# Weights for the end of the attention at other steps, and three query stripes moved into sequence 1's own steps

**Trace summary.** How to read it: one execution, slowest core, us unless ns; L and a number is a source line. 1 busy time by engine, 2 the same in 40 slices (tenths; PEclk the granted TensorE clock), 3 DMA queues, 4 the chain that set the end, 5 groups by cost and what they waited for, 6 DMA issues and landing times.

```text
span 2325.5 us, 64844 instructions; the slowest of 8 cores (2310.3 to 2325.5 us)
## 1 busy us (share of the span) xinstructions
PE 2168.3 (93%) x25336; PEld 1177.4 (51%) x25336; DVE 1079.3 (46%) x1632; ACT 1416.4 (61%) x1808; POOL 714.1 (31%) x588
## 2 busy tenths in 40 slices
PE   2899999999889999999997999999999799999998
PEld 1466665665444444444444666666555344444443
DVE  5555555654336542433433455555433653343353
ACT  4499998998744443223211999999998554332321
POOL 2555555563212211311226222222210221132122
PEclk9999999999999999999998999999999999999999
DMA  9510113336537640211285111110235673022122
GB/s 226 115 26 19 34 28 78 88 87 143 137 94 189 194 120 31 73 46 46 59 168 116 21 21 28 21 28 12 77 86 185 171 181 116 1 73 68 28 86 82
DMA packets 199143, 197.74 MB, mean 85 GB/s; under 512 B 146753, under 2 KB 156481, under 8 KB 198594
## 3 DMA queue, kind: packets, MB, share of 16 engines
q1 hardware_dynamic: 184786, 159.51, 25.4%
q0 software_dynamic: 13584, 33.57, 8.3%
q10 hardware_dynamic: 480, 0.53, 0.1%
HBM read 128.80 MB, written 50.07 MB: 77 GB/s over the span
## 4 chain that ended last, share of the span: by engine, by line
PE 81%; DVE 5%; issue 3%; DMA 3%; ACT 3%; SPq 3%; POOL 2%; ACTq 0%; DVEq 0%; POOLq 0%
PE ps L396 81%; ACT R L1029 2%; SPq L945 1%; DMA D<-D 1%; DMA R<-x 1%; POOL R L514 1%; SPq L736 1%; DVE nst_b L415 1%; DVE nst_b L416 1%; DMA vpscr<-R 0%; DVE R L1354 0%; DMA sm<-sm 0%; DVE R L1293 0%; POOL R L578 0%; ACT R L1060 0%
## 5 line engine op out<-in xcount | busy, mean ns | idle before, releaser
L396 PE MATMUL ps<-R 64*64 64x512 bf16 (+2 forms) x15456 | 1558.0, 379 | 52.9 <-ACT R L1029 9.7
L1029 ACT ACTIVATE R<-ps 128x1024 bf16<-128x1024 f32 x1024 | 1004.0, 1023 | 145.5 <-PE ps L396 128.2
L396 PEld LDWEIGHTS ps<-R 64*64 64x64 bf16 (+2 forms) x15456 | 732.5, 105 | 697.7 <-issue 213.6
L396 PE MATMUL ps<-R,WQK 64*64 64x512 bf16 (+1 forms) x4032 | 375.2, 386 | 21.9 <-DVE R L1200 12.3
L396 PE MATMUL ps<-WVO,R 64*64 64x256 bf16 (+3 forms) x4368 | 298.5, 298 | 53.2 <-DMA R<-R 46.2
L514 POOL TENSOR_TENSOR R<-R 128x512 bf16<-128x512 f32 x128 | 180.8, 1432 | 451.3 <-DVE R L1163 451.3
L427 ACT ACTIVATE nst_m<-nst_m,sm 128x1 f32<-128x1 f32 x128 | 37.3, 292 | 394.9 <-DVE nst_m L421 394.7
L396 PEld LDWEIGHTS ps<-WVO,R 64*64 64x64 bf16 (+1 forms) x4368 | 180.0, 106 | 155.7 <-issue 74.0
L396 PE MATMUL ps<-R,D 128*128 128x512 bf16 x1024 | 237.0, 385 | 23.0 <-DMA D<-D 13.7
L396 PEld LDWEIGHTS ps<-R,WQK 64*64 64x64 bf16 (+1 forms) x4032 | 162.4, 108 | 128.4 <-issue 38.1
L1215 DVE RECIPROCAL D<-D 128x512 f32<-128x512 f32 x62 | 207.7, 3350 | 5.1
(11 more groups left out here) (111 smaller groups left out, 1287.1 us busy)
## 6 DMA issues: line engine op xcount, KB each, us to landing
R<-x SPq DMA_DIRECT2D x54, 512.0 KB, 5.1
xscr<-R SPq DMA_DIRECT2D x32, 512.0 KB, 3.0
R<-xscr SPq DMA_DIRECT2D x24, 512.0 KB, 4.4
out<-R SPq DMA_DIRECT2D x24, 512.0 KB, 3.4
R<-R SPq DMA_DIRECT2D x256, 32.0 KB, 2.0
WQK<-x SPq DMA_DIRECT2D x10, 512.0 KB, 3.8
x1scr<-WQK SPq DMA_DIRECT2D x10, 512.0 KB, 4.8
R<-x1scr SPq DMA_DIRECT2D x10, 512.0 KB, 4.7
```

What stands on the lines that cost most here:

```text
L396: return t.matmul(out, lhsT, rhs, start=start, stop=stop, skip_group_check=True, **kw)
L1029: sc.activation(out=P(n * 16 + kt), in_=PS[kt % 2][:, :], func=AF.Exp, scale=0.125).then_inc(ex.sem, ex.up((seq, n, kt)))
```

**Timings so far.**

| what | value |
|---|---|
| median of 3 runs | 2332.6 us (2326.88 to 2572.44) |
| profiled execution | 2327.07 us, span 2325.5 us |
| spans of the cores | 2310.3 to 2325.5 us |
| TensorE busy | 2168.3 us, 93% of the span |
| ScalarE busy | 1416.4 us, 61% |
| VectorE busy | 1079.3 us, 46% |
| GpSimd busy | 714.1 us, 31% |
| moved by DMA | 197.74 MB, mean 85 GB/s |
| R<-R, 32 KB, four per roped unit | 256 issues, 2.0 us to landing |

**Computes.**

```python
x = x + attn_a(layernorm(x))      # (16, 2048, 1024), 16 heads of 64, rope on q and k, softmax, out projection w_o
x = x + ffn(layernorm(x))         # complex 512x512 map from tensor-train factors
x = x + attn_b(layernorm(x))      # one head of 1024: softmax(mask * (q k^T) / 32) v, then Wproj
x = x + ffn(layernorm(x))

def attn_a(x):
    q, k = rope((x @ w_q.T).reshape(b, s, 16, 64)), rope((x @ w_k.T).reshape(b, s, 16, 64))
    v = (x @ w_v.T).reshape(b, s, 16, 64)
    att = softmax(einsum('bqhd,bkhd->bhqk', q, k) / 8)
    return einsum('bhqk,bkhd->bqhd', att, v).reshape(b, s, 1024) @ w_o.T
```

**Patch.** Value weights of a group go to one of two places in turn, so a group's load waits only for the group two before it. All weight loads hang on a table of steps and are issued after the step's eighth scores. The "a" units' weights (bqT) are loaded once, five of them at their final place and three copied there, where before every tile was loaded twice. The "w" units' weights (bvT) wait for a unit of an earlier step. In sequence 1 the query stripes 1 to 3 of a group are projected in that group's own steps 0 to 2, so only five rope units stand ahead of step 0 in place of eight, and steps 24 to 26 get one unit each where they had none. Scores wait for the ropes of the four key stripes one at a time.

```diff
@@ -60,23 +60,43 @@
...
-        pre = [("v", 0, m) for m in range(8)] + [("k", 0, s) for s in range(4)] + [("q", 0, s) for s in range(4)]
+        pre = [("v", 0, m) for m in range(8)] + [("k", 0, s) for s in range(4)] + [("q", 0, 0)]
+    kq = []
+    for g in range(4):
+        if seq == 0:
+            kq += [("k", g + 1, s) for s in range(4)] + [("q", g + 1, s) for s in range(4)] if g < 3 else []
+            continue
+        kq += [("q", g, s) for s in (1, 2, 3)]
+        if g < 3:
+            kq += [("k", g + 1, 0), ("k", g + 1, 1), ("k", g + 1, 2), ("q", g + 1, 0), ("k", g + 1, 3)]
     steps = []
     late = [("a", i, 0) for i in range(8)] + [("u", 0, 0)] + [("w", i, 0) for i in range(7)]
     for n in range(NSTEP):
-        g, j = n // 8, n % 8
-        us = []
-        if g < 3:
-            us = [("k" if j < 4 else "q", g + 1, j % 4), ("v", g + 1, j)]
+        us = [kq[n]] if n < len(kq) else []
+        if n < 24:
+            us.append(("v", n // 8 + 1, n % 8))
         elif seq == 0:
             us = [late[2 * (n - 24)], late[2 * (n - 24) + 1]]
-        elif seq == 1 and n >= 27:
+        elif n >= 27:
             us = [("o", 2 * (n - 27) + w, 0) for w in range(2)]
         steps.append(us)
     return pre, steps
 EARLY = [0, 10]
+KQ_AT = [{4: ("k", 2), 9: ("q", 2), 12: ("k", 3), 17: ("q", 3)},
+         {1: ("k", 1), 3: ("q", 1), 9: ("k", 2), 11: ("q", 2), 17: ("k", 3), 19: ("q", 3)}]
+V_AT = {2: 2, 10: 3}
+BK_AT = {5: (0,), 6: (1,), 7: (2,), 8: (3,), 13: (6,), 14: (7,), 18: (4,), 19: (5,)}
+BQ_AT = {16: (0,), 20: (1,), 21: (2,), 24: (5,), 25: (6, 7)}
+BV_AT = {24: (0,), 26: (1,), 27: (2,), 28: (3,), 29: (4,), 30: (5, 6), 31: (7,)}
+WP_AT = {25: (0, 1), 26: (2, 3, 4), 27: (5, 6, 7)}
+WO_AT = [{28: (0, 1), 29: (2, 3), 30: (4, 5), 31: (6, 7)}, {24: (0, 1, 2), 25: (3, 4, 5), 26: (6, 7)}]
...
@@ -84,8 +104,8 @@
            11: "SAAAA", 12: "SAAA", 13: "SAFFA", 14: "SAFF", 15: "SFAFF", 16: "SAAF", 17: "SAAAA"},
     "two": {2: "SAFFF", 3: "SFFFF", 4: "SFFFA", 5: "SAFFA", 6: "SAFFF", 7: "SAAFA", 8: "SAAA", 9: "SAAFF",
             10: "SAAFF", 11: "SAAFF", 12: "SAAFF", 13: "SAAFF", 14: "SAFFF", 15: "SAFFF", 16: "SAAAAA", 17: "SAAAA"},
-    "none": {2: "SA", 3: "S", 4: "SAA", 5: "SAAA", 6: "SA", 7: "SAAA", 8: "SA", 9: "SAAAA", 10: "SAAA", 11: "SA",
-             12: "SAAA", 13: "SA", 14: "SAAA", 15: "SA", 16: "SA", 17: "SAAAA"},
+    "r": {2: "SAFFF", 3: "SFFF", 4: "SFFA", 5: "SAFFA", 6: "SAFA", 7: "SAFFA", 8: "SAFA", 9: "SAFFA", 10: "SAAA",
+          11: "SAAAA", 12: "SAAA", 13: "SAA", 14: "SA", 15: "SA", 16: "SAA", 17: "SAAAA"},
 }
@@ -214,13 +234,20 @@
...
         bqrep, bkrep, bvrep = (R3[:, i * 1024:(i + 1) * 1024] for i in range(3))
-        def wslot(u):
-            return WQK[:, u % 4 * 1024:u % 4 * 1024 + 1024]
+        def bqtile(et):
+            if et == 0:
+                return Db[:, 2048:3072]
+            return WQK[:, (et - 1) * 1024:et * 1024] if et < 3 else R0[:, et * 1024:(et + 1) * 1024]
+        def bvtile(et):
+            o = (et + 2) % 4 * 1024
+            return WQK[:, o:o + 1024]
         def bkc(c):
             if c < 6:
-                return WVO[:, (c if c < 4 else c + 2) * 1024:(c if c < 4 else c + 2) * 1024 + 1024]
+                return WVO[:, c * 1024:c * 1024 + 1024]
             return R2[:, 14336 + (c - 6) * 1024:15360 + (c - 6) * 1024]
         def xo(t):
...
@@ -240,7 +267,9 @@
         sinT = R7[:, 2048:4096]
         wkb = WQK[:, 0:2048]
         wqb = WQK[:, 2048:4096]
-        wvb = WVO[:, 4096:6144]
+        def wvb(gr):
+            return WVO[:, 4096 + gr % 2 * 2048:6144 + gr % 2 * 2048]
         xhT2 = [Db[:, 0:1024], Db[:, 1024:2048]]
         xh2 = Db[:, 2048:3072]
...
@@ -520,17 +550,18 @@
                 r_add.sem, r_add.up((seq, i)))
             g.wait_ge(r_add.sem, r_add.at((seq, i)))
-        def pool_next_block(g, seq, i):
-            kind, gr, st = units[seq][i][2]
-            if st == (7 if kind == "v" else 3) and gr < 3:
-                g.wait_ge(un.sem, un.at((seq, i)))
-                if kind == "v":
-                    g.dma_start(out=wvb, in_=wv_d[gr + 1]).then_inc(wv_ld.sem, wv_ld.up((seq, gr + 1)))
-                elif kind == "k":
-                    g.dma_start(out=wkb, in_=wk_d[gr + 1]).then_inc(wk_ld.sem, wk_ld.up((seq, gr + 1)))
-                else:
-                    g.dma_start(out=wqb, in_=wq_d[gr + 1]).then_inc(wq_ld.sem, wq_ld.up((seq, gr + 1)))
+        def pool_block(g, seq, kind, gr):
+            if kind == "v":
+                if gr >= 2:
+                    g.wait_ge(un.sem, un.at((seq, uindex[seq][("v", gr - 2, 7)])))
+                g.dma_start(out=wvb(gr), in_=wv_d[gr]).then_inc(wv_ld[gr % 2].sem, wv_ld[gr % 2].up((seq, gr)))
+                return
+            g.wait_ge(un.sem, un.at((seq, uindex[seq][(kind, gr - 1, 3)])))
+            if kind == "k":
+                g.dma_start(out=wkb, in_=wk_d[gr]).then_inc(wk_ld.sem, wk_ld.up((seq, gr)))
+            else:
+                g.dma_start(out=wqb, in_=wq_d[gr]).then_inc(wq_ld.sem, wq_ld.up((seq, gr)))
 ...
@@ -560,14 +591,24 @@
             g.tensor_copy(out=o0, in_=acc).then_inc(fw.sem, fw.up((ci, "out")))
             g.wait_ge(fw.sem, fw.at((ci, "out")))
-        def pool_weight_tile(g, u):
-            if u < 4:
-                g.wait_ge(un.sem, un.at((0, uindex[0][("k" if u < 2 else "q", 3, 3)])))
+        def pool_bq_tile(g, et):
+            if et in (1, 2):
+                g.wait_ge(un.sem, un.at((0, uindex[0][("k", 3, 3)])))
+            elif et >= 3:
+                g.wait_ge(un.sem, un.at((0, uindex[0][("v", 3, 7)])))
+            g.dma_start(out=bqtile(et), in_=bqT_d[et]).then_inc(bq_ld[et].sem, bq_ld[et].up(et))
+        def pool_bv_tile(g, et):
+            if et < 2:
+                g.wait_ge(un.sem, un.at((0, uindex[0][("q", 3, 3)])))
+            elif et < 4:
+                g.wait_ge(un.sem, un.at((0, uindex[0][("a", et - 1, 0)])))
+                g.wait_ge(bq_mv.sem, bq_mv.at(2))
             else:
-                g.wait_ge(un.sem, un.at((0, uindex[0][("a" if u < 12 else "w", (u - 4) % 8, 0)])))
-            src = bqT_d[u] if u < 8 else bvT_d[u - 8]
-            g.dma_start(out=wslot(u), in_=src).then_inc(wst_ld[u % 4].sem, wst_ld[u % 4].up(u))
+                g.wait_ge(un.sem, un.at((0, uindex[0][("w", et - 4, 0)])))
+            g.dma_start(out=bvtile(et), in_=bvT_d[et]).then_inc(bv_ld[et % 4].sem, bv_ld[et % 4].up(et))
         def pool_first_norm(g, i):
...
-        def pool_late_loads(g, seq, n):
+        def pool_loads(g, seq, n):
             g.wait_ge(sc_m.sem, sc_m.at((seq, n, 7)))
-            if seq == 0 and n < 28:
-                if n == 24:
-                    g.wait_ge(un.sem, un.at((0, uindex[0][("v", 3, 7)])))
-                for c in (2 * (n - 24), 2 * (n - 24) + 1):
+            if n in KQ_AT[seq]:
+                pool_block(g, seq, *KQ_AT[seq][n])
+            if n in V_AT:
+                pool_block(g, seq, "v", V_AT[n])
+            if seq == 0:
+                for c in BK_AT.get(n, ()):
+                    if c == 4:
+                        g.wait_ge(un.sem, un.at((0, uindex[0][("v", 2, 7)])))
+                    g.dma_start(out=bkc(c), in_=bkT_d[:, c * 1024:(c + 1) * 1024]).then_inc(
+                        wab_ld[0].sem, wab_ld[0].up(c))
+                for et in BQ_AT.get(n, ()):
+                    pool_bq_tile(g, et)
+                for c in WP_AT.get(n, ()):
                     g.dma_start(out=R0[:, 8192 + c * 1024:9216 + c * 1024],
                                 in_=wp_d[:, c * 1024:(c + 1) * 1024]).then_inc(wab_ld[1].sem, wab_ld[1].up(c))
-            elif seq == 0:
+                for et in BV_AT.get(n, ()):
+                    pool_bv_tile(g, et)
+            if n in WO_AT[seq]:
+                if n == 24:
+                    g.wait_ge(un.sem, un.at((1, uindex[1][("v", 3, 7)])))
                 if n == 28:
                     g.wait_ge(un.sem, un.at((0, uindex[0][("u", 0, 0)])))
-                for c in (2 * (n - 28), 2 * (n - 28) + 1):
+                for c in WO_AT[seq][n]:
                     g.dma_start(out=WVO[:, c * 1024:(c + 1) * 1024],
-                                in_=wo_d[:, c * 1024:(c + 1) * 1024]).then_inc(wo_ld.sem, wo_ld.up((0, c)))
-            elif n < 27:
-                if n == 24:
-                    g.wait_ge(un.sem, un.at((1, uindex[1][("v", 3, 7)])))
-                for c in ((0, 1, 2), (3, 4, 5), (6, 7))[n - 24]:
-                    g.dma_start(out=WVO[:, c * 1024:(c + 1) * 1024],
-                                in_=wo_d[:, c * 1024:(c + 1) * 1024]).then_inc(wo_ld.sem, wo_ld.up((1, c)))
-            elif n < 31:
+                                in_=wo_d[:, c * 1024:(c + 1) * 1024]).then_inc(wo_ld.sem, wo_ld.up((seq, c)))
+            if seq == 1 and 27 <= n < 31:
+                if n == 27:
+                    g.wait_ge(un.sem, un.at((1, uindex[1][("q", 3, 3)])))
                 src, w = ((vpscr, 1), (ascr, 0))[(n - 27) // 2]
```

(102 more changed lines are left out.)

**After the run.** The kernel now needs 0.5% less time.

The changed kernel takes 2319.07 us, median of 16 runs, beside 2328.07 us of the kernel before, also of 16. The ratio is 0.995 with a 95% interval of 0.9932 to 0.9969: faster by about 11.6 us (0.005 x 2328), less than 2% but clear of zero. The profiled execution took 2322.34 us with spans of 2290.1 to 2320.1 us; the mean over its eight cores is 2302.1 us, against 2317.4 us before, so a mean core gained 15.3 us. The interval of the ratio goes from 7.2 to 15.8 us, and the mean core's gain lies inside it.

The account below looks back on a forecast made before the run. The prediction took the attention stages as bound by TensorE, with ScalarE's exponentials close behind. Its terms, 12.3 + 7.3 + 1.5 - 1 = 20 us gained from 2332.6 us, led to a stated 2311 us, range 2299 to 2325.

Parts of the forecast that it names:

- Two idles at the end of sequence 0's attention: End of sequence 0's attention: TensorE idles of 6.21 and 6.12 us behind GpSimd's wait counted as gone, 12.3 us gained.
- Sequence 1 starts after five rope units in place of eight: Start of sequence 1's attention: step 0, which waited 8.08 us for the eighth rope unit's eviction, gains 7.3 us.
- The three rope units in steps 24 to 26 of sequence 1: Sequence 1, steps 24 to 26, where ScalarE was busy 19.93 of 20 us: 1 us charged for all three units.
- Value weights in two places and loads at other steps: Attention steps: two places alone remove almost no idle; with loads moved away from step 24, 1.5 us allowed.
- The forecast way to a slower time: GpSimd's new wait and moved loads delay norm or rope; four steps stall 6 us each, 2338 or 2350 us; slower 0.03.

**Why the prediction was right in its range and too large in its middle.**

The prediction was 2311 us, range 2299 to 2325, from a counted gain of 20 us (20.1 by its terms; 2332.6 less 20 is 2312.6, not 2311). Measured were 2319.07 us beside 2328.07: a gain of 9 us between the medians and 11.6 us by the ratio, about half of what was counted. That the time came within 8 us of the forecast is in part luck: 2332.6 us was the median of three executions, 4.5 us above that of 16, and a term that was too small made up for a part of those that were too large. The main cause of the gain is one wait in GpSimd's program order: with only the weights of the "w" units asked for at their old steps, so that GpSimd waits for an unfinished unit again, the last four steps of sequence 0's attention went from 76.5 to 88.0 us and the mean span from 2302.1 to 2316.2 us. The main cause of what is missing is in steps 0 to 23 of sequence 0, which became 6.8 us longer (400.5 to 407.3 us) where 1.5 us less was counted: idles of TensorE beside a late packet of instructions rose there from 0.9 to 4.9 us a core.

- **Two idles at the end of sequence 0's attention are gone: 12.3 us.** GpSimd stood for a weight load's place and held the norm, the next load of x and so an eviction back. Right in mechanism, too small in size: the last four steps gave 16.9 us, of which 11.5 were lost again with that wait put back. The two idles were the visible part. Behind each of them TensorE also ran at 1.2 GHz for a while (14.5 us in these four steps before, none after, granted clock 0.89 and then 1.00). The Trainium skill, "TensorE: Matmul & The Clock Gate", section "HAM oscillation — how this bites in real kernels", says that an array that waits goes back to the low clock and starts its next work cold; the trace agrees. The other 5.4 us did not come back with the wait; they may belong to the bytes that are no longer loaded there, which was argued and not shown.
- **Sequence 1 starts after five rope units in place of eight: 7.3 us.** Right: 7.1 us, and 6.6 us were lost again with eight units ahead.
- **The three rope units in steps 24 to 26 of sequence 1, which had none, cost 1 us.** Too low: 2.3 us. Full steps of sequence 1 had ScalarE busy 96% of the time, and from that it was read that ScalarE sets the length of these steps. A step without such units took 15.2 us, a full one 16.1 to 16.4, one with a rope unit alone 15.8 to 16.2 in the mean of the cores. So one unit already costs most of what a full set costs; that TensorE's order of work sets the length then was not shown.
- **Value weights in two places and loads at other steps: 1.5 us gained.** This is the step that failed; it was an allowance with no row behind it. Steps 4, 8 and 16 did become shorter (by 1.0, 0.8 and 2.6 us). But one load now runs where a packet with TensorE's next instructions is due: steps 9 and 10 took 37.4 us in place of 32.4, and with that one load moved by a step they took 32.4 again, for 2.0 us more in step 8. Steps 18 and 21 grew by 2.1 and 1.1 us; on some cores each has an idle of the same kind (0.9 to 1.8 us), and in step 18 the load of group 3's query weights also delayed the next load of x. No run took steps 18 and 21 apart. And group 1's value weights, asked for at 40 us in place of 88, ran among the loads and transposes of x that feed the first units: step 0 ended 2.5 us later, and 2.1 us of that was gone when this load alone was put back. In step 0 itself, which takes 21.3 us for 18.9, a wait of 3.3 us for a bank came up, while the scores no longer wait for the last rope's copy ahead of it; with the load put back the two nearly cancel (step 0 ended at 119.8 us, 119.4 before).
- **The metric.** The sum was made for one core, and the mean core gained 15.3 us between the two profiled executions, the slowest of eight 9 to 11.6 us over many. That the slowest core gains less is not shown: the interval of the ratio, 7.2 to 15.8 us, holds both, and the slowest core's distance from the mean of its cores was much the same, 12.8 us after and 13.7 before.

The forecast way to a slower time was that moved loads delay norm or rope and cost stalls of 6 us each. It came true in kind, in two ways and at a smaller size. At the end of step 9 TensorE stood for 2.0 to 4.5 us, through the instruction packet and not through norm or rope. In step 18 it was the norm: VectorE waited 2.4 to 4.7 us for x behind the weights, where it had waited up to 0.5 us, and TensorE on six cores 0.9 to 1.9 us for the eviction behind it.

The Trainium skill, "Runtime: NRT & Kernel Launch", section "Instruction fetch mechanics", says that an engine's instructions are refilled in blocks of 16 KiB through a DMA queue of its own, at a cost that is mostly hidden. The size agrees (213 packets, 3.49 MB). The cost was hidden in most steps; in step 9 it was not, 4.45 us on the slowest core, and over sequence 0's attention such idles came to 10.2 us a core. There the measurement decides.

**What to carry to other kernels.**

Before a load is put into an engine's queue, ask what stands behind it there: a load that waits for a place may hold up a norm, a store and another load, and the idle shows up two engines further on under another name. When loads are moved "out of the way", look for what they meet at the new place; in a kernel of 65,000 instructions the instruction stream is one of the users of the DMA engines. A gap that the profile calls "issue", in the middle of a unit whose operands are there, is where to look for it: in six profiles all 253 such idles over 0.7 us in sequence 0's attention ended 1.1 to 1.6 us behind an instruction packet. And an allowance in a sum needs a row behind it as much as a gain does.

**What the runs showed of the hardware.**

A packet of 16 KB in the instruction queue came about every 6.2 us (median) in steps 0 to 23, 0.4 of a step, and most came unseen even beside loads. A load of 512 KB (with conversion to bf16) whose packets were under way when one was due delayed it by 3.5 us in the mean of the cores, and TensorE stood for 2.0 to 4.5 us; two loads together, one step earlier, gave 1.2 to 2.6 us. TensorE went on 1.1 to 1.6 us after the packet's end, in 253 idles of 253. Behind the idle in step 9 TensorE's clock fell from 2.4 to 1.2 GHz for 3.4 to 6.8 us on seven of the eight cores, which made step 10 longer there (17.0 to 18.3 us); on the eighth, whose clock stayed, step 10 took 16.2 us as before.
